# A four-layer gated layer stack in split fp16: first step in another order, one weight sum for two, the last pair by tiles, identity products ahead of the first product

## The chip, the cores and the metric

The kernel runs on one core of a Trainium2 chip. Its engines work from queues of their own and meet at semaphores: TensorE (PE) multiplies, VectorE (DVE), ScalarE (ACT) and GpSimd (POOL) work on elements, SyncE (SP) and POOL issue DMAs. The metric is the time of one execution on the device in microseconds, as the median of several.

## What is computed

x has 64 samples of 16 x 8 positions and 1024 channels, fp32. Four layers of the same form follow one another, each with its own W (1024 x 1024), b and a threshold of 0.1:

```
def layer(coeffs, W, b, threshold):
    gate = sigmoid(einsum('bcnd,ed->bcne', coeffs, W) + b)
    gated = coeffs * gate
    return where(abs(gated) < threshold, 0.0, gated)

x = x + layer(group_norm(x, G=32, eps=1e-5), W, b, threshold)     # four times
```

The group norm takes mean and variance of 32 channels over a sample's 128 positions.

## The kernel before

Channels lie on the partitions, and 512 columns (four samples) make a block; a step handles two blocks, eight steps a layer, 32 in all. The product of a step is one 2 x 2 by 2 x 2 product of quarters (A of the weights, B of the normalised x) done in seven phases of a Strassen kind, named A11_B11, A12_B21, S2_T2, S1_T1, S3_T3, S4_B22, A22_T4, where S and T are sums of quarters. Step 0 uses eight plain phases (FIRST_PHASES), since the sums of its weights aren't there yet. Weights and x are each split into two fp16 halves (`w_hi`, `w_lo`, `n_hi`, `n_lo`), and three of the four cross products are taken. A phase has four tiles (`e` 0 to 3), each twelve matmuls of 128x512 into one PSUM bank: `n_hi` by `w_hi`, `n_hi` by `w_lo`, `n_lo` by `w_hi`, four each. So step 0 has 32 tiles and a later step 28.

Who does what: DVE takes the statistics of x (L843), sums products of phases (L790), multiplies by the gate (L825), applies the threshold (L832: keep) and makes the low weights (L924) and the low half of some splits (L888; in step 0 L882). ACT normalises x (L660), rounds the high halves (`n_hi`, L677 and L683), makes the high weights (L728), the gates (L642) and the magnitudes (L650). POOL turns statistics into coefficients (L1016 to L1024), makes most `n_lo` (L1039, in step 0 L1045), the T sums, the S sums of weights (combine, L1087 to L1101), and adds x to a finished pair of output tiles with a DMA that accumulates (L1033: x from DRAM onto `gated`). SP loads x and weights and stores each pair after that DMA (L454).

Each row of weights gets a scale from the sum of its magnitudes. For that ACT reads the landed weights (sum_piece, L708), two halves per quarter `e`, each 128x1024 with an accumulator; TensorE multiplies each of the two sums, spread over 128 columns, with an identity in fp32 (spread_sums, L546), which puts the sums of all rows on each partition; DVE takes the maximum (scale_weights, L896) and works out the scale. Layer 0 does this ahead of and within its first tiles, and a later layer's four quarters are prepared two steps apart during the layer before; the products then go on after the maximum is taken.

The order of all engines is written by hand: a step has 14 slots, and tables give the slot of each job (as HIGH_WEIGHT_SLOT, FIRST_LOW_WEIGHT_SLOT, FIRST_PREP). Ahead of slot 0 there is a list for step 0. In step 0 of the kernel before, (1,0), that is the first quarter of layer 1, has its sums spread at tile (5,0), and tile (6,0) waits for its maximum. In the names, (B22,1) is pair 1 (tiles 2 and 3) of quarter B22, C11, C22, C12 and C21 are the four quarters of the output, and a pair of output tiles is a post; C21+1 in the last step is the last of all.

Of the kernel before, what the change touches and what calls it, by code (L numbers as in the profile page):

```python
# [6 lines left out]
P = 128  # L7
# [7 lines left out]
LAYERS = 4  # L15
# [5 lines left out]
W_SUM_LIMIT = 8192.0  # L21
# [70 lines left out]
SUM_WEIGHT_SLOT = [3, 4]  # L92
# [6 lines left out]
FIRST_PREP = {"load": [-SLOTS], "sum": [1, 2], "scale": [8], "combine": [13, 14, 15, 18], "high": [12, 14, 17, 21],  # L99
              "low": [13, 15, 19, 22], "store": [14, 16, 20, 23]}  # L100
PREP = {"load": [LOAD_WEIGHT_SLOT], "sum": SUM_WEIGHT_SLOT, "scale": [SCALE_WEIGHT_SLOT], "combine": COMBINE_SLOT,
# [4 lines left out]
                          (3, 4): 10, (3, 2): 11, (2, 3): 13, (3, 3): 13}  # L106
FIRST_LOW_WEIGHT_SLOT = {(0, 2): 4, (0, 3): 6, (1, 2): 7, (1, 3): 7, (0, 4): 8, (1, 4): 8, (2, 2): 11, (2, 4): 12,
                         (3, 4): 12, (3, 2): 13, (2, 3): 14, (3, 3): 14}
# [7 lines left out]
def build(nc, x_dram, w_dram, b_dram, thr_dram, w_split, out_dram):  # L116
# [6 lines left out]
    with ExitStack() as ctx:  # L123
# [20 lines left out]
        split_hi = sb("split_hi", [P, 2, QUARTER * P], F16)  # L144
        split_lo = sb("split_lo", [P, 2, QUARTER * P], F16)
# [12 lines left out]
        w_sum = sb("w_sum", [P, QUARTER, 2], F32)  # L158
# [21 lines left out]
        summed = [sem(f"summed{r}") for r in range(GATED_RING)]  # L180

# [28 lines left out]
        w_combined = sem("w_combined")  # L210
        w_hi_ready = sem("w_hi_ready")
# [97 lines left out]
        def low_count(step, phase, pair):  # L309
# [3 lines left out]
            first = len(FIRST_LOW_ON_POOL if on_pool else FIRST_LOW_ON_DVE)  # L313
            return first + len(order) * (step - 1) + order.index((phase, pair)) + 1
# [4 lines left out]
        def wait_first_low(engine, quarter, pair):  # L319
            if (quarter, pair) in FIRST_LOW_ON_POOL:  # L320
                engine.wait_ge(lo_pool, FIRST_LOW_ON_POOL[quarter, pair])
            else:
                engine.wait_ge(lo_dve, FIRST_LOW_ON_DVE[quarter, pair])
# [15 lines left out]
        def post_of(slot):  # L339
# [6 lines left out]
            if step < 1 or step >= steps or r not in POST_SLOT:  # L346
                return None
            return step, POST_SLOT[r]

# [82 lines left out]
        def _(sp):  # L432
# [50 lines left out]

            for e in range(2):
                load_x(0, e)
# [13 lines left out]
            for slot in range(-SLOTS, SLOTS * steps + 5):  # L499
# [10 lines left out]
                for phase, at in enumerate(RELOAD_SLOT):  # L510
                    done, first = divmod(slot - at, SLOTS)
                    if first == 0 and 0 <= done < steps - 1 and done % layer_steps == layer_steps - 1:
                        reload(done, phase)
            for r in range(GATED_RING):
                sp.wait_ge(stored[r], 16 * len(range(r, POSTS * steps, GATED_RING)))

        @block.tensor
        def _(pe):
            passes = [(w, n, k) for w, n in ((w_hi, n_hi), (w_lo, n_hi), (w_hi, n_lo)) for k in range(QUARTER)]

            def tile(step, phase, e):
# [3 lines left out]
                for w, n, k in passes:  # L525
# [5 lines left out]
                    if step == 1 and k == 0 and w is w_hi and n is n_hi and phase in (S2_T2, S1_T1, S3_T3, S4_B22):  # L531
                        pe.wait_ge(w_lo_ready, weights_done(0, e, {S2_T2: 2, S4_B22: 2, S3_T3: 3, S1_T1: 4}[phase]))
# [649 lines left out]
```

## Time and profile before

| | us |
|---|---|
| median of 3 runs | 2389.55 (2388.67 to 2390.37) |
| the profiled execution | 2388.63 |
| its span in the trace | 2387.0 |
| TensorE busy | 2347.9 (98%) |
| DVE, ACT, POOL busy | 1963.4 (82%), 1975.5 (83%), 1858.4 (78%) |
| mean granted clock of TensorE | 0.995 of full |

TensorE is the bound: the page's chain of work that ended last lies on it for 94% of the span. The other three engines are busy for four fifths of it and share the same slots, so their order decides only where TensorE comes to wait. A row of the trace's order of time gives the start, the duration, the engine, the line and the operation (output, then inputs), how many instructions were merged, and in brackets the idle time of the engine ahead of it and what ended that. An fp32 matmul stands in the trace as two.

### The profile page before, as it was taken

The page shows a single profiled execution, that of the slowest core. Times are in us where ns is not written, and L with a number is a line of the kernel's source. Part 1 is how long each engine was busy: PE and PEld are TensorE (multiplying, and loading weights), DVE is VectorE, ACT ScalarE, POOL GpSimd, SP SyncE. Part 2 cuts the span into 40 slices and gives each one's busy share as a digit, 9 for nine tenths or more (in the row PEclk, how much of TensorE's full clock was granted, in tenths as well). Part 3 has the DMA queues.
Part 4 walks back from the last instruction along what each step waited for, and adds up shares of the span by engine and source line. Part 5 has one row for each costly group of instructions (what it writes and reads, how often), then busy time and mean ns, then how long its engine had stood idle before and what let it go on. Part 6 is the DMA issues. An engine that isn't in the chain of part 4 may idle for free.

```text
span 2387.0 us, 32807 instructions
## 1 busy us (share of the span) xinstructions
PE 2347.9 (98%) x10864; PEld 1067.4 (45%) x10864; DVE 1963.4 (82%) x2681; ACT 1975.5 (83%) x3422; POOL 1858.4 (78%) x1401
## 2 busy tenths in 40 slices
PE   6999999999999999999999999999999999999997
PEld 3444444444444444444444444444444444444443
DVE  8887888888888888888879888888887787777764
ACT  7988988889788889888898888898887887887863
POOL 3888878888788887878878787887878877777763
PEclk9999999999999999999999999999999999999999
DMA  5667776679877688676997766777797776666755
GB/s 212 172 177 202 196 206 177 184 190 257 263 200 192 165 219 212 181 204 160 291 250 182 217 165 184 209 201 192 189 262 202 206 174 179 162 153 179 185 115 133
DMA packets 244203, 465.66 MB, mean 195 GB/s; under 512 B 16448, under 2 KB 37952, under 8 KB 244032
## 3 DMA queue, kind: packets, MB, share of 16 engines
q1 hardware_dynamic: 174400, 329.32, 39.4%
q0 software_dynamic: 69632, 134.23, 33.9%
q8 instruction: 86, 1.41, 0.2%
q14 instruction: 85, 0.70, 0.1%
HBM read 307.25 MB, written 156.24 MB: 194 GB/s over the span
## 4 chain that ended last, share of the span: by engine, by line
PE 94%; DVE 3%; POOL 1%; issue 1%; ACT 0%; DMA 0%; POOLq 0%; SPq 0%; ACTq 0%; DVEq 0%
PE banks L535 94%; DVE w_lo L924 1%; DVE stats L843 1%; DVE n L874 0%; DMA xs<-x_t 0%; PE banks L546 0%; DVE gated L825 0%; ACT banks L650 0%; DVE gated L832 0%; POOL gated L1033 0%; DVE n_lo L882 0%; DVE n_lo L888 0%; POOL n_lo L1045 0%; POOL coef_turned L1020 0%; DVE group_stats L854 0%
## 5 line engine op out<-in xcount | busy, mean ns | idle before, releaser
L535 PE MATMUL banks<-n_lo,w_hi 128*128 128x512 f16 x3472 | 891.3, 379 | 0.4 <-POOL n_lo L1039 0.4
L535 PE MATMUL banks<-n_hi,w_hi 128*128 128x512 f16 x3472 | 891.1, 379 | 0.0
L535 PE MATMUL banks<-n_hi,w_lo 128*128 128x512 f16 x3472 | 890.8, 379 | 0.0
L660 ACT ACTIVATE n<-xs,coef 128x128 f32<-128x128 f32 x2016 | 836.4, 499 | 4.7 <-DVE coef L862 4.7
L642 ACT ACTIVATE banks<-banks,bias,z_scale 128x512 f32<-128x512 f32 x512 | 361.5, 742 | 288.7 <-DVE banks L790 284.4
L535 PEld LDWEIGHTS banks<-n_lo,w_hi 128*128 128x128 f16 x3472 | 339.6, 98 | 410.3 <-POOL n_lo L1039 0.8
L535 PEld LDWEIGHTS banks<-n_hi,w_lo 128*128 128x128 f16 x3472 | 339.7, 98 | 409.5
L535 PEld LDWEIGHTS banks<-n_hi,w_hi 128*128 128x128 f16 x3472 | 339.8, 98 | 407.3
L832 DVE SCALAR_TENSOR_TENSOR gated<-banks,threshold,gated 128x1024 f32<-128x1024 f32 x256 | 328.4, 1283 | 112.3 <-ACT banks L650 108.9
L1033 POOL DMA_DIRECT2D gated<-out_t x192 | 235.5, 1226 | 224.6 <-DVE gated L832 222.0
L843 DVE BATCH_NORM_STATS2 stats<-xs 128x6 f32<-128x256 f32 x1024 | 353.9, 414 | 10.9 <-DMA xs<-x_t 5.8
L1039 POOL TENSOR_TENSOR n_lo<-t_b,n_hi 128x1024 f16<-128x1024 f32 x124 | 281.6, 2271 | 66.0 <-ACT n_hi L677 66.0
L650 ACT ACTIVATE banks<-gated 128x1024 f32<-128x1024 f32 x256 | 260.8, 1019 | 83.9 <-DVE gated L825 83.9
L825 DVE SCALAR_TENSOR_TENSOR gated<-banks,n 128x1024 f32<-128x1024 f32 x256 | 307.9, 1203 | 25.5 <-ACT banks L642 15.1
L1039 POOL TENSOR_TENSOR n_lo<-n,n_hi 128x1024 f16<-128x1024 f32 x93 | 249.6, 2684 | 0.0
L1039 POOL TENSOR_TENSOR n_lo<-t_a,n_hi 128x1024 f16<-128x1024 f32 x93 | 221.4, 2380 | 0.0
L790 DVE TENSOR_TENSOR banks<-u_sum,banks 128x1024 f32<-128x1024 f32 x124 | 151.6, 1222 | 73.6 <-PE banks L535 73.4
L677 ACT ACTIVATE n_hi<-n 128x1024 f16<-128x1024 f32 x186 | 195.3, 1051 | 2.7 <-PE banks L535 2.7
L790 DVE TENSOR_TENSOR u_sum<-u_sum,banks 128x1024 f32<-128x1024 f32 x124 | 150.3, 1212 | 36.3 <-PE banks L535 36.3
L790 DVE TENSOR_TENSOR v_sum<-u_sum,banks 128x1024 f32<-128x1024 f32 x62 | 75.6, 1220 | 125.5 <-PE banks L535 125.5
L888 DVE TENSOR_TENSOR n_lo<-n,n_hi 128x1024 f16<-128x1024 f32 x93 | 171.3, 1842 | 0.0
L1077 POOL TENSOR_TENSOR t_b<-n,t_b 128x1024 f32<-128x1024 f32 x62 | 160.2, 2584 | 14.0 <-DVE split_lo L924 14.0
(96 smaller groups left out, 1962.8 us busy)
## 6 DMA issues: line engine op xcount, KB each, us to landing
out_t<-gated SPq DMA_DIRECT2D x256, 512.0 KB, 6.0
xs<-out_t SPq DMA_DIRECT2D x192, 512.0 KB, 6.1
gated<-out_t POOLq DMA_DIRECT2D x192, 512.0 KB, 7.2
xs<-x_t SPq DMA_DIRECT2D x64, 512.0 KB, 5.8
gated<-x_t POOLq DMA_DIRECT2D x64, 512.0 KB, 7.3
landed<-w_t SPq DMA_DIRECT2D x24, 512.0 KB, 4.6
w_split<-split_hi SPq DMA_DIRECT2D x84, 128.0 KB, 4.7
w_split<-split_lo SPq DMA_DIRECT2D x84, 128.0 KB, 3.6
```

What stands on the lines that cost most here:

```text
L535: last = nc.tensor.matmul(banks[:, bank(step, phase, e // 2).start + e % 2, :], w[:, phase, e, k * P:(k + 1) * P], n[:, quarter, k, :], st ...
L642: last = nc.scalar.activation(z, z, ACT.Sigmoid, bias=bias[:, layer, QUARTER * half + e:QUARTER * half + e + 1], scale=z_scale[:, layer, e ...
L650: nc.scalar.activation(z_of(step, post), gated[:, n % GATED_RING, :, :], ACT.Abs).then_inc(magnitudes, 1)
L660: last = nc.scalar.activation(of_sample(to, s), of_sample(src, s), ACT.Identity, scale=coef[:, b % 2, 0, col:col + 1], bias=coef[:, b % 2, ...
L677: nc.scalar.activation(n_hi[:, q % N_RING, 2 * pair:2 * pair + 2, :], src, ACT.Copy).then_inc(hi_ready, 1)
L790: nc.vector.tensor_tensor(product if to is None else to[:, rows, :], saved[:, rows, :], product, ALU.add).then_inc(ready, 1)
L825: nc.vector.scalar_tensor_tensor(out=gated[:, n % GATED_RING, :, :], in0=z_of(step, post), scalar=1.0 / X_SCALE, in1=normed(post_quarter(p ...
L832: nc.vector.scalar_tensor_tensor(out=gated[:, n % GATED_RING, :, :], in0=z_of(step, post), scalar=threshold[:, layer:layer + 1], in1=gated ...
L843: last = nc.vector.bn_stats(stats[:, :, col:col + 2].rearrange("p v s -> p s v"), half)
L888: nc.vector.tensor_tensor(n_lo[:, q, rows, :], low_source(step, phase, pair), n_hi[:, q, rows, :], ALU.subtract).then_inc(lo_dve, 1)
L1033: nc.gpsimd.dma_start(gated[:, r, :, :], src[blk + c, chunk:chunk + 2].rearrange("a p n -> p a n"), accum_op=ALU.add).then_inc(summed[r], 16)
L1039: nc.gpsimd.tensor_tensor(n_lo[:, q, rows, :], low_source(step, phase, pair), n_hi[:, q, rows, :], ALU.subtract).then_inc(lo_pool, 1)
```

## The change

Four things are changed together.

1. **One sum for two.** ACT sums a quarter's weights with one operation over 128x2048 (sum_weights) in place of two over 128x1024, and spread_sums is one matmul for two. The limit of the scale is doubled accordingly.
2. **The order of the first step.** Both first pairs of x are loaded ahead of all weights. The first normalising is divided anew between ACT and DVE, by tiles in place of pairs. All eight first `n_lo` are made by POOL (five were; DVE had three). The lists and slot tables of ACT and DVE are changed; high and low weights of layer 0 count on semaphores of their own. The sums of (0,2) are spread ahead of the first product and those of (0,3) within the first tile (both behind it before); those of (1,0) at tile (5,2).
3. **Identity products.** Ahead of the first product TensorE multiplies the identity with itself eight times, in fp32, into a bank that is overwritten later.
4. **The end.** The last pair goes through the gate as two single tiles, and x for the last two pairs is loaded ahead by SP and added by POOL and DVE, not by the accumulating DMA.

```diff
-W_SUM_LIMIT = 8192.0
+W_SUM_LIMIT = 16384.0
...
-FIRST_LOW_ON_DVE = {(B11, 0): 1, (B11, 1): 2, (B21, 0): 3}
-FIRST_LOW_ON_POOL = {(B21, 1): 1, (B12, 0): 2, (B12, 1): 3, (B22, 0): 4, (B22, 1): 5}
+FIRST_NORM_ON_ACT = [(1, 0), (3, 1), (2, 0), (4, 0), (4, 1), (6, 0), (6, 1), (7, 0)]
+FIRST_NORM_ON_DVE = [(0, 0), (0, 1), (1, 1), (2, 1), (3, 0), (5, 0), (5, 1), (7, 1)]
...
+WARM_UP = 8
...
-SUM_WEIGHT_SLOT = [3, 4]
+SUM_WEIGHT_SLOT = 4
...
-FIRST_PREP = {"load": [-SLOTS], "sum": [1, 2], "scale": [8], "combine": [13, 14, 15, 18], "high": [12, 14, 17, 21],
+FIRST_PREP = {"load": [-SLOTS], "sum": [1], "scale": [7], "combine": [13, 14, 15, 18], "high": [12, 14, 17, 21],
...
+            def load_last_x(pair):
+                xp = 8 * steps + pair
+                before, k = divmod(xp - X_RING, 8)
+                wait_normed(sp, before, *pair_order(before)[k])
+                src, blk = x_of(LAST)
+                chunk, c = post_chunk(C21 + pair)
+                sp.dma_start(xs[:, last_x(pair), :, :], src[blk + c, chunk:chunk + 2].rearrange("a p n -> p a n"))\
+                    .then_inc(x_loaded[last_x(pair)], 16)
...
+            load_x(0, 0)
+            load_x(0, 1)
             for e in range(2):
-                load_x(0, e)
                 load_piece(0, e, 0)
                 load_piece(0, e, 1)
...
+                if slot == SLOTS * LAST + 6:
+                    load_last_x(0)
+                    load_last_x(1)
...
+            store_last_tile(0)
+            store_last_tile(1)
...
-                pe.wait_ge(w_summed, 2 * n + 2)
-                for h in range(2):
-                    last = nc.tensor.matmul(spread_bank(layer, e)[:, h * P:(h + 1) * P],
-                                            w_sum[:, e, h:h + 1].to_broadcast([P, P]), identity[:],
-                                            start=True, stop=True)
-                last.then_inc(w_spread, 1)
+                pe.wait_ge(w_summed, n + 1)
+                nc.tensor.matmul(spread_bank(layer, e)[:, 0:P], w_sum[:, e:e + 1].to_broadcast([P, P]), identity[:],
+                                 start=True, stop=True).then_inc(w_spread, 1)
...
+                    if (i, e, k) == (0, 0, 0) and w is w_lo:
+                        spread_sums(0, 3)
...
             spread_sums(0, 0)
             spread_sums(0, 1)
+
+            pe.wait_ge(w_summed, 2)
+            for _ in range(WARM_UP):
+                nc.tensor.matmul(banks[:, 2 * QUARTER - 1, 0:P], identity[:], identity[:], start=True, stop=True)
+            spread_sums(0, 2)
...
-                    if (i, e) == (5, 0):
+                    if (i, e) == (5, 2):
                         pe.wait_ge(kept, nth(0, C21) + 1)
                         spread_sums(1, 0)
...
-                    if (i, e) == (0, 0):
-                        spread_sums(0, 2)
-                        spread_sums(0, 3)
...
+                    pieces, dump = first_landing[e][:], w_hi[:, 2 * (e // 2):2 * (e // 2) + 4, 2 + e % 2, :]
+                else:
+                    pieces, dump = landed[:].rearrange("p h a n -> p (h a) n"), w_parts[:].rearrange("p h a n -> p (h a) n")
+                nc.scalar.activation(dump, pieces, ACT.Abs, accum_out=w_sum[:, e:e + 1]).then_inc(w_summed, 1)
...
+            last_sum(1)
+            for i in range(2):
+                last_gating(i)
+            for i in range(2):
+                last_keep(i)
+
+            dve.wait_ge(last_kept, 2)
+            dve.wait_ge(x_loaded[last_x(1)], 16 * ((8 * steps + 1) // X_RING + 1))
+            nc.vector.tensor_tensor(gated[:, last_ring, 1, :], gated[:, last_ring, 1, :], xs[:, last_x(1), 1, :],
+                                    ALU.add).then_inc(last_tiles[1], 1)
...
+                if (step, post) == (LAST, C21):
+                    pool.wait_ge(x_loaded[last_x(0)], 16 * (8 * steps // X_RING + 1))
+                    nc.gpsimd.tensor_tensor(gated[:, r, :, :], gated[:, r, :, :], xs[:, last_x(0), :, :], ALU.add)\
+                        .then_inc(last_added, 1)
+                    return
...
             coefficients(0)
+            first_low_part(B11, 0)
+            first_low_part(B11, 1)
             coefficients(1)
+            first_low_part(B21, 0)
             first_low_part(B21, 1)
...
+            nc.gpsimd.tensor_tensor(gated[:, last_ring, 0, :], gated[:, last_ring, 0, :], xs[:, last_x(1), 0, :],
+                                    ALU.add).then_inc(last_tiles[0], 1)
```

The functions last_sum, last_gate, last_gating, last_magnitude and last_keep do for one tile of the last pair what sum_c21, gate, gating, magnitude and keep do for a pair.

ACT's queue from its table load to the first `n_hi` splits and on, before (`t_a`, `t_b`, `u_sum` and `v_sum` hold the landed weights of quarters 0 to 3):

```order
L708 ACT_TABLE_LOAD
L708 ACTIVATE w_hi,w_sum<-t_a 128x2x512
L708 ACTIVATE w_lo,w_sum<-t_a 128x2x512
L708 ACTIVATE w_hi,w_sum<-t_b 128x2x512
L708 ACTIVATE w_lo,w_sum<-t_b 128x2x512
L728 ACTIVATE w_hi<-t_a,w_scale 128x2x512
L660 ACTIVATE n<-xs,coef 128x128 x8
L683 ACTIVATE n_hi<-n 128x1024 x2
L728 ACTIVATE w_hi<-t_b,w_scale 128x2x512
L708 ACTIVATE w_hi,w_sum<-u_sum 128x2x512
L708 ACTIVATE w_lo,w_sum<-u_sum 128x2x512
```

and now:

```order
L769 ACT_TABLE_LOAD
L769 ACTIVATE w_hi,w_sum<-t_a 128x4x512
L716 ACTIVATE n<-xs,coef 128x128 x4
L769 ACTIVATE w_hi,w_sum<-t_b 128x4x512
L739 ACTIVATE n_hi<-n 128x1024 x2
L769 ACTIVATE w_hi,w_sum<-u_sum 128x4x512
L788 ACTIVATE w_hi<-t_a,w_scale 128x2x512
L769 ACTIVATE w_hi,w_sum<-v_sum 128x4x512
L788 ACTIVATE w_hi<-t_b,w_scale 128x2x512
```

The first `n_hi` moved ahead of the first high weights, which now stand behind the third sum.

DVE's queue in the later half of step 0, around the maximum of (1,0), before:

```order
L825 SCALAR_TENSOR_TENSOR gated<-banks,n 128x1024
L832 SCALAR_TENSOR_TENSOR gated<-banks,threshold,gated 128x1024
L924 SCALAR_TENSOR_TENSOR w_lo<-t_b,w_scale,w_hi 128x2x512
L924 SCALAR_TENSOR_TENSOR w_lo<-t_b,w_scale,w_hi 128x512
L843 BN_STATS stats<-xs 128x2x3 x4
L849 STREAM_TRANSPOSE stats_turned<-stats 128x96
L854 BN_AGGR group_stats<-stats_turned 128x2
L896 TENSOR_REDUCE w_max<-banks 128x1
L899 TENSOR_SCALAR w_max<-w_max 128x1
```

and now:

```order
L908 SCALAR_TENSOR_TENSOR gated<-banks,n 128x1024
L915 SCALAR_TENSOR_TENSOR gated<-banks,threshold,gated 128x1024
L976 TENSOR_REDUCE w_max<-banks 128x1
L979 TENSOR_SCALAR w_max<-w_max 128x1
L982 RECIPROCAL w_inv<-w_max 128x1
L985 TENSOR_SCALAR w_scale<-w_inv 128x1
L988 RECIPROCAL w_unscale<-w_scale 128x1
L990 TENSOR_SCALAR z_scale<-w_unscale 128x1
L1004 SCALAR_TENSOR_TENSOR w_lo<-t_b,w_scale,w_hi 128x2x512
```

The maximum moved ahead of the two low weights and the statistics.

DVE's queue at its end, before:

```order
L790 TENSOR_TENSOR banks<-u_sum,banks 128x1024
L832 SCALAR_TENSOR_TENSOR gated<-banks,threshold,gated 128x1024
L825 SCALAR_TENSOR_TENSOR gated<-banks,n 128x1024
L832 SCALAR_TENSOR_TENSOR gated<-banks,threshold,gated 128x1024
```

and now:

```order
L908 SCALAR_TENSOR_TENSOR gated<-banks,n 128x1024
L887 TENSOR_TENSOR banks<-u_sum,banks 128x512
L915 SCALAR_TENSOR_TENSOR gated<-banks,threshold,gated 128x1024
L887 TENSOR_TENSOR banks<-u_sum,banks 128x512
L892 SCALAR_TENSOR_TENSOR gated<-banks,n 128x512 x2
L898 SCALAR_TENSOR_TENSOR gated<-banks,threshold,gated 128x512 x2
L1102 TENSOR_TENSOR gated<-gated,xs 128x512
```

The last pair's operations are half as wide, the first sum stands ahead of the keep of the pair before, and an add is new.

## Rows read from the trace of the kernel before

**Rows 1.** Windows: from:to, length, busy us (instructions) per engine, TensorE clock, DMA

```profile
0.00:60.00 60.00, 41.37 (x165) 18.75 (x166) 50.16 (x127) 42.64 (x70) 20.19 (x31) 0.94 0.58 211
60.00:120.00 60.00, 57.01 (x259) 25.64 (x258) 49.69 (x74) 54.19 (x102) 49.37 (x44) 0.97 0.69 171
120.00:2340.00 2220.00, 2219.64 (x10307) 1009.67 (x10305) 1837.99 (x2460) 1862.00 (x3232) 1777.33 (x1320) 1.00 0.74 197
32.00:34.00 2.00, 2.00 (x6) 0.75 (x5) 2.00 (x7) 2.00 (x3) 0.09 (x1) 0.50 0.44 96
```

**Rows 2.** Order of time, TensorE, at the first products

```profile
17.89 1.98 PE L563 MATMUL banks<-n_hi,w_hi 128*128 128x512 f16 x4 [4.04 <-ACT n_hi L683]
...
24.58 1.03 PE L563 MATMUL banks<-n_hi,w_hi 128*128 128x512 f16 x4
...
31.16 1.89 PE L563 MATMUL banks<-n_hi,w_lo 128*128 128x512 f16 x4 [2.96 <-DVE w_lo L924]
```

**Rows 3.** Order of time, TensorE, second half of step 0 and on

```profile
81.99 1.03 PE L563 MATMUL banks<-n_lo,w_hi 128*128 128x512 f16 x4
...
93.78 1.02 PE L563 MATMUL banks<-n_hi,w_hi 128*128 128x512 f16 x4 [3.00 <-issue]
...
116.19 1.03 PE L535 MATMUL banks<-n_hi,w_hi 128*128 128x512 f16 x4
...
129.23 0.60 PE L535 MATMUL banks<-n_lo,w_hi 128*128 128x512 f16 x2 [0.36 <-POOL n_lo L1039]
```

**Rows 4.** Chain of waits: start, duration, what; two pieces in the middle

```profile
656.93 0.44 PE banks L546 x4
657.38 145.04 PE banks L535 x672
```

**Rows 5.** Order of time, DVE

```profile
8.88 1.41 DVE L843 BATCH_NORM_STATS2 stats<-xs 128x6 f32<-128x256 f32 x4 [2.46 <-DMA xs<-x_t]
...
86.59 4.48 DVE L924 SCALAR_TENSOR_TENSOR w_lo<-t_b,w_scale,w_hi 128x1024 f16<-128x1024 f32 x2
...
93.32 0.36 DVE L896 TENSOR_REDUCE w_max<-banks 128x1 f32<-128x256 f32 x1
```

**Rows 6.** Order of time, TensorE and DVE, at the end

```profile
2368.86 1.03 PE L535 MATMUL banks<-n_lo,w_hi 128*128 128x512 f16 x4
2369.99 1.23 DVE L790 TENSOR_TENSOR banks<-u_sum,banks 128x1024 f32<-128x1024 f32 x1 [1.24 <-PE banks L535]
2371.13 1.28 DVE L832 SCALAR_TENSOR_TENSOR gated<-banks,threshold,gated 128x1024 f32<-128x1024 f32 x1
```

**Rows 7.** By source: accumulating DMAs (first), stores (last two), 2370 to the end

```profile
L1033 POOL DMA_DIRECT2D gated<-out_t x3: 1203/1203/1206, 2367.5 to 2376.8; - x3
...
L454 SPq DMA_DIRECT2D out_t<-gated x4: 372/372/373, 2370.4 to 2383.6; - x4
...
DMA to landing us min/median/max: 2.8/4.8/6.3
```

**Rows 8.** Order of time, ACT

```profile
6.23 1.06 ACT L708 ACTIVATE w_hi<-t_a 128x1024 f16<-128x1024 f32 x1 [3.24 <-DMA t_a<-w_t]
7.19 0.19 ACT L708 ACTIVATION_READ_ACCUMULATOR w_hi<-t_a 128x1 f32 x1
...
12.49 1.13 ACT L728 ACTIVATE w_hi<-t_a,w_scale 128x1024 f16<-128x1024 f32 x1
```

**Rows 9.** Order of time, POOL

```profile
44.32 4.64 POOL L1087 TENSOR_TENSOR t_a<-t_a 128x512 f32<-128x512 f32 x1 [1.74 <-DVE w_lo L924]
49.04 1.27 POOL L1091 TENSOR_TENSOR t_a<-t_a 128x512 f32<-128x512 f32 x1
...
79.17 2.14 POOL L1045 TENSOR_TENSOR n_lo<-n,n_hi 128x1024 f16<-128x1024 f32 x1
...
93.50 0.18 POOL L1016 TENSOR_TENSOR group_stats<-group_stats,eps 128x1 f32<-128x1 f32 x1 [3.02 <-DVE group_stats L854]
...
117.25 1.10 POOL L1016 TENSOR_TENSOR group_stats<-group_stats,eps 128x1 f32<-128x1 f32 x1 [2.70 <-DVE group_stats L854]
```

More of the change, by code:

```diff
@@ L180, in build @@
         summed = [sem(f"summed{r}") for r in range(GATED_RING)]
+        last_added = sem("last_added")
+        last_products_added = sem("last_products_added")
+        last_gates = sem("last_gates")
+        last_gated = sem("last_gated")
+        last_magnitudes = sem("last_magnitudes")
+        last_kept = sem("last_kept")
+        last_tiles = [sem(f"last_tile{i}") for i in range(2)]
         stats_ready = sem("stats_ready")
@@ L262, in wait_normed @@
             if step > 0:
-                engine.wait_ge(normed_act, 8 + 16 * (step - 1) + 2 * j + 2)
-            elif j % 2 == 0:
-                engine.wait_ge(normed_act, j + 2)
-            else:
-                engine.wait_ge(normed_dve, j + 1)
+                engine.wait_ge(normed_act, len(FIRST_NORM_ON_ACT) + 16 * (step - 1) + 2 * j + 2)
+            else:
+                on_act, on_dve = ([order.index((j, c)) + 1 for c in range(2) if (j, c) in order]
+                                  for order in (FIRST_NORM_ON_ACT, FIRST_NORM_ON_DVE))
+                if on_act:
+                    engine.wait_ge(normed_act, max(on_act))
+                if on_dve:
+                    engine.wait_ge(normed_dve, max(on_dve))
         def bank(step, phase, pair):
@@ L312, in low_count @@
             order = [q for q in itertools.product(range(PHASES), range(2)) if (q in LOW_ON_POOL) == on_pool]
-            first = len(FIRST_LOW_ON_POOL if on_pool else FIRST_LOW_ON_DVE)
-            return first + len(order) * (step - 1) + order.index((phase, pair)) + 1
+            return (8 if on_pool else 0) + len(order) * (step - 1) + order.index((phase, pair)) + 1
         def wait_low(engine, step, phase, pair):
@@ L319, in wait_first_low @@
         def wait_first_low(engine, quarter, pair):
[L320 to L323, printed above, removed]
+            engine.wait_ge(lo_pool, first_split_pair(quarter, pair))
         def low_source(step, phase, pair):
@@ L345, in post_of, with last_x @@
                 step, r = step - 1, SLOTS
-            if step < 1 or step >= steps or r not in POST_SLOT:
+            if step < 1 or step >= steps or r not in POST_SLOT or (step, POST_SLOT[r]) == LAST_PAIR:
                 return None
             return step, POST_SLOT[r]
+        LAST = steps - 1
+        LAST_PAIR = (LAST, C21 + 1)
+        last_ring = (POSTS * steps - 1) % GATED_RING
+        def last_x(pair):
+            return (8 * steps + pair) % X_RING
         def norms_of(slot):
@@ L958, in _ @@
             aggregate(3)
-            spread_coef(2)
-            normalise_pair(5)
-            for e in range(QUARTER):
-                low_weights(0, e, 1)
+            low_weights(0, 1, 1)
+            low_weights(0, 2, 1)
             spread_coef(3)
-            normalise_pair(7)
+            normalise(7, 1)
+            low_weights(0, 3, 1)
             for slot in range(-SLOTS, SLOTS * steps + 2):
@@ L982, in _ @@
                         sum_c21(step, 0)
-                if r == 0 and step > 1:
+                if r == 0 and 1 < step < steps:
                     sum_c21(step - 1, 1)
+                if slot == SLOTS * steps:
+                    last_sum(0)
                 done = post_of(slot - 1)
```

200 lines of the change are left out of this document (122 added, 78 removed).

## The prediction

> **What bounds the kernel now.** I read the windows first. TensorE is idle for 18.6 us up to 60 and for 3.0 from 60 to 120; from there to 2340 it is busy for 2219.64 of 2220.00 us [rows 1]. So a faster or slower engine in the middle is worth nothing unless TensorE comes to wait, and there are three places to win: the head up to the end of step 0, instructions that TensorE itself loses, and the tail behind its last product. The profiled execution took 2388.63 us, 0.92 less than the median of 2389.55; I sum against the former and add 0.92.
>
> The head. TensorE's first product starts at 17.89 and step 1 at 116.19 [rows 2, 3]. Step 0 has 32 tiles of twelve 128x512 matmuls. The chain gives the price of a tile at full clock: 672 matmuls, 56 tiles, in 145.04 us, so 2.59 each [rows 4]; 32 make 82.9. It took 98.3, so 15.4 us are lost. The first tile, at the lower clock, and two pairs of weight sums end at 24.58, 6.69 us for 2.59 of work: 4.1 [rows 2]. Ahead of 31.16 it waits 2.96 for the low weights of DVE. Ahead of 93.78 it waits 3.00, and the last eight tiles from there to 116.19 take 22.4 for 20.7: 1.7 [rows 2, 3]. One more pair of sums is 0.4, by [rows 4]. What is left of the 15.4, 3.2, is half clock behind 31.16: .50 in 32:34 [rows 1].
>
> The 3.00 us are named "issue", but the trace shows what is waited for: the maximum of the first later weight sum runs on DVE at 93.32 for 0.36 us, and TensorE starts at 93.78. On DVE it stands behind two products of low weights that took 4.48 us together [rows 5].
>
> The tail. TensorE ends at 2369.89 (2368.86 + 1.03). The last pair's chain over DVE and ACT reaches the accumulating DMA of POOL at 2376.8, and its store is issued at 2383.6 and lands 2.8 us later [rows 6, 7]. With the span's end at 2387.0, 17.1 us pass without a product.
>
> **Part by part. One weight sum for two.** ACT's operation over 128x2048 is new; one over 128x1024 takes 1.06 and 0.19 for the accumulator [rows 8], so I take 2.3 by doubling the first, 0.2 less than the two it replaces, off the path. On TensorE one of two fp32 matmuls goes. In the middle the two take 0.44 us of the path [rows 4]; one is worth 0.22, and 11 such places lie behind step 0: **2.4 us**, all on the path, since TensorE waits for nothing there (bounds 2.2 to 2.6).
>
> **The start.** The second load lands at 6.23 (weights), the fourth at 8.88 (x) [rows 5, 8]: 1.32 us each. After the change both x come ahead of all weights, and ACT does the first sum, four normalise operations, the second sum, two n_hi, the third sum, then the first high weights. The third sum waits for the tenth load, 8.88 + 6 x 1.32 = 16.8; with 2.3 of sum and 1.13 of high weights [rows 8] the first product starts at about **20.0**, 2.1 later than now (bounds 18.5 to 21.5). What goes is the stall ahead of 31.16, as low weights come earlier on DVE and no n_lo stands ahead of them; its half clock; and most of the 1.5 us of sums in the first tile.
>
> Eight identity products are 16 matmuls in a trace, as a fp32 one leaves two. No row has them; the nearest is a pair of sums, four matmuls of the same size, with 0.44 at full clock [rows 4]: 16 take 1.8, or 3.5 at half clock. They start once the second sum is done, about 14.4, and ACT's third sum and high weights hide them up to 20.0; with that cover gone they would cost up to 3.5, and at the least nothing, which I take.
>
> Whether they raise the clock: the group at 17.89 stood behind 4.04 us of idle and took 1.98 where the one at 24.58 took 1.03 [rows 2]; now the gap is filled to within 1.5 us. Gain 0 to 2.6, I take 2. The Trainium skill ("TensorE: Matmul & The Clock Gate", "What's actually happening") says that the throttled clock is the default state and that activity releases it; the row at 17.89 agrees, and by that rule the gain would be nearly the full 2.6.
>
> **n_lo on POOL.** All eight first n_lo are POOL's now: three more at 2.14 [rows 9], 6.4 us, put where POOL idles (20.19 of 60 us busy, [rows 1]). But they end in a queue: the last, that of (B22,1), ended at 81.31 (79.17 + 2.14) and TensorE used it at 82.4, the third matmul of the group at 81.99: 1.1 us of slack [rows 3, 9]. TensorE's lead ends there. POOL is busy with combines and coefficients ahead of it; I let it come forward by 0 to 2.4 us. TensorE, up to 8 us early by its own sum, goes on some 2 us early (bounds 0 to 3.5), and the rest of its gain is spent in this wait.
>
> **The maximum.** In DVE's new order it stands ahead of the two low weights at 86.59 [rows 5]: it can run there, 4 us ahead of the need at 90.8. The 3.00 and the 1.7 of half clock go, 4.7 us (bounds 1.7, if the wait on POOL lowers the clock in their stead, to 4.8). So step 0 ends at about 109.4, 6.8 early.
>
> **Step 1** takes part of it back. At 129.23 TensorE already waits 0.36 for an n_lo of POOL [rows 3], so it keeps only what POOL comes forward. POOL idles 3.02 us ahead of 93.50 and 2.70 ahead of 117.25, both for statistics of DVE [rows 9], with smaller gaps some 8.7 between 90 and 127, and DVE has two low weights moved behind the statistics that end the second gap. I take half: **4.5 us of lead** survive (bounds 2.5 to 8).
>
> **The tail.** The last pair goes tile by tile, and its x, loaded early, is added by DVE and POOL. Behind TensorE's end DVE has the keep of the pair ahead, 1.28; the five steps of the last pair, 6.8 us from 2369.99 to 2376.8, are half as long for a tile, 3.4; the add is half of 1.23, hand-offs 0.3 more; a store of half the size takes at most 2.8, and 0.6 remain to the span's end [rows 6, 7]: 9.0. POOL's way (2.14 for the pair ahead, 1.27 for the other tile [rows 9]) ends within a us of it. I take 9.7, as the stores share a queue: **7.4 us** of 17.1 go (bounds 5 to 8.3). The two loads of x wait on SP for a free buffer; the stores behind them have most of a step.
>
> Sum: 4.5 + 2.4 + 7.4 = 14.3; 2388.63 - 14.3 + 0.92 is **2375**.
>
> **Rivals.** *All lead is given back.* POOL's work in step 1 doesn't come forward, since its gaps end with other engines' work. For it: TensorE waits for POOL there today. Gain 2.4 + 7.4, time 2379.7.
>
> *POOL moves along.* Its gaps are all for DVE, and DVE gets free of the 4.48 us. Then nearly the whole head comes out: 20.0 + 82.9 + 0.9 of sums is 103.8, 12.4 early, 2367 at the least; with 8 kept 2371.7.
>
> *Stores limit the tail.* The accumulating DMA that starts at 2367.5 stays; if it takes 6.0 as the last one's 6.8 suggests, and its store the 6.3 that one of four took [rows 7], it lands at 2379.8, 10 us behind TensorE, and the last stores may queue behind it. Gain 3.5 in place of 7.4: 2379; with the first rival 2383.6.
>
> *Slower: DVE shuts POOL out in step 0.* The same kind of combine took 1.27 at 49.04 and 4.64 at 44.32, beside four low weights of DVE [rows 9]. If each of the eight n_lo were drawn out by those 3.4 us, the last would end 27 us later, at 108; TensorE would lose 26 there, and 2388.6 + 26 - 4.7 - 9.8 + 0.9 is 2401. It decides from where POOL's queue is 16 us late. Against it: four low weights in a row stand nowhere in DVE's new order up to there, and the n_lo at 79.17 took 2.14. The Trainium skill ("SBUF — State Buffer", "Who interferes with whom") says that a VectorE instruction with two SBUF inputs and a GpSimd one that reads SBUF shut each other out, and that the order of issue decides who blocks; low weights are such instructions, and the row at 44.32 agrees.
>
> *The identity products don't raise the clock.* That costs up to 2.6 at the head, but TensorE waits for (B22,1) anyway: within 0.5 of the forecast, and part of it. So is the long ACT sum: it puts 2.3 us in one slot where 1.25 stood, and what a delay of 1 us could cost once is below 1 us.
>
> **Chances.** Forecast (2372 to 2378) 0.58; lead given back 0.15; POOL moves along 0.13; stores 0.08; stores and lead given back 0.04; POOL shut out 0.02. The range 2369 to 2381.5 leaves out the last two and the far half of "moves along". 0.2%, about what a measurement of this kernel can tell from no change, is 4.8 us: faster is below 2384.8, slower above 2394.3. Only POOL shut out is slower, 0.02; the double rival lies at the edge and goes to the same, 0.04; faster 0.94.
>
> **What would show it.** First product near 20, its group of four in about 1.03; no wait for low weights up to 50; one wait on POOL's n_lo near 80, none near 93; step 1 from about 109; waits on POOL's n_lo of some 2 us between 125 and 160; 0.22 less at each later sum; 9 to 10 us from the last product to the end. I am wrong if step 1 takes back nothing or all of the lead, or if the end isn't set by one of the last two tiles.

## The result, and the profile after

The changed kernel takes 2383.23 us (median of 9, 2382.72 to 2384.61) against 2388.67 of the kernel before beside it (9 runs); the ratio is 0.9975, with an interval of 0.9967 to 0.9984. That is 0.23% faster: 5.4 us, where 14.3 were forecast, and outside the range of 2369 to 2381.5. The profiled execution has a span of 2381.5 us, 5.5 less than before.

The windows of TensorE (the columns are those of [rows 1]):

```profile
0.00:60.00 60.00, 41.80 (x188) 20.91 (x189) 48.13 (x124) 42.03 (x62) 24.65 (x34) 1.00 0.60 211
60.00:120.00 60.00, 57.25 (x259) 25.68 (x258) 48.67 (x75) 54.14 (x101) 50.87 (x45) 0.97 0.72 183
120.00:2340.00 2220.00, 2214.11 (x10260) 1004.83 (x10259) 1833.79 (x2459) 1859.75 (x3209) 1775.15 (x1319) 1.00 0.75 197
```

The third line is the surprise. From 120 to 2340 TensorE was idle for 0.36 us before [rows 1]; now it is idle for 5.9. The three waits of step 1 below are nearly all of it.

TensorE in order of time, at the first products:

```profile
16.03 3.62 PE L618 MATMUL banks<-identity 128*128 128x128 f32 x16
...
20.36 1.07 PE L606 MATMUL banks<-n_hi,w_hi 128*128 128x512 f16 x4 [0.28 <-ACT w_hi L788]
...
35.47 0.60 PE L606 MATMUL banks<-n_lo,w_hi 128*128 128x512 f16 x2 [0.31 <-POOL n_lo L1146]
...
53.99 1.04 PE L606 MATMUL banks<-n_hi,w_lo 128*128 128x512 f16 x4 [1.51 <-DVE w_lo L1004]
```

Against [rows 2]: the first product starts at 20.36, 2.5 us later than at 17.89, but its group of four takes 1.07 in place of 1.98. The eight identity products (16 records) took 3.62 us under ACT's work. The wait of 2.96 for low weights at 31.16 is gone; one of 1.51 has come at 53.99.

TensorE later on, with every wait from 80 us to the end of step 1, and the group behind the two long ones:

```profile
81.51 0.67 PE L606 MATMUL banks<-n_lo,w_hi 128*128 128x512 f16 x2 [2.75 <-POOL n_lo L1146]
81.98 1.91 PE L606 MATMUL banks<-n_hi,w_hi 128*128 128x512 f16 x4
...
112.35 1.03 PE L579 MATMUL banks<-n_hi,w_hi 128*128 128x512 f16 x4
...
128.84 1.04 PE L579 MATMUL banks<-n_hi,w_hi 128*128 128x512 f16 x4 [0.79 <-DVE gated L915]
...
139.88 1.01 PE L579 MATMUL banks<-n_lo,w_hi 128*128 128x512 f16 x2 [3.52 <-POOL n_lo L1140]
140.68 1.91 PE L579 MATMUL banks<-n_hi,w_hi 128*128 128x512 f16 x4
...
163.94 0.61 PE L579 MATMUL banks<-n_lo,w_hi 128*128 128x512 f16 x2 [1.47 <-POOL n_lo L1140]
```

Against [rows 3]: the wait of 3.00 at 93.78 is gone, but one of 2.75 for POOL's n_lo of (B22,1) stands at 81.51, with half clock behind it (1.91 for a group; the granted clock is 0.50 in 82:84, the lower of the two levels, 1.2 of 2.4 GHz). Step 1 starts at 112.35, 3.8 us earlier than at 116.19. Then step 1 waits for 0.79, 3.52 and 1.47 us, and behind 139.88 the clock falls once more (0.50 in 140:142). Before, it waited for 0.36 there.

The chain of waits in the middle of the kernel (start, duration, what):

```profile
659.89 0.22 PE banks L589 x2
660.11 145.04 PE banks L579 x672
```

One sum takes 0.22 where two took 0.44 [rows 4], and the 56 tiles behind it the same 145.04.

The end, in order of time, all engines:

```profile
2370.38 1.03 PE L579 MATMUL banks<-n_lo,w_hi 128*128 128x512 f16 x4
...
2375.51 1.27 POOL L1255 TENSOR_TENSOR gated<-gated,xs 128x512 f32<-128x512 f32 x1 [0.42 <-DVE gated L898]
2376.22 1.10 DVE L1102 TENSOR_TENSOR gated<-gated,xs 128x512 f32<-128x512 f32 x1
2376.80 1.40 SPq L481 DMA_DIRECT2D out_t<-gated  x2
```

The last product ends at 2371.41; 10.1 us later the span ends, where it was 17.1 [rows 6, 7]. But TensorE itself ends 1.5 us later than before (2369.89), although the sums gave it 2.4. So up to the end of step 1 it lost 3.9 us net: step 0 handed over a lead of 3.8, and step 1 took 7.8, of which 5.8 are the three waits and some 1.7 the half clock behind 139.88.

Where step 1 loses is seen on DVE and POOL. DVE of the changed kernel, in order of time:

```profile
121.13 4.13 DVE L1004 SCALAR_TENSOR_TENSOR w_lo<-u_sum,w_scale,w_hi 128x512 f16<-128x512 f32 x1
125.19 1.21 DVE L908 SCALAR_TENSOR_TENSOR gated<-banks,n 128x1024 f32<-128x1024 f32 x1
...
146.73 4.34 DVE L1004 SCALAR_TENSOR_TENSOR w_lo<-v_sum,w_scale,w_hi 128x512 f16<-128x512 f32 x1
151.00 1.21 DVE L908 SCALAR_TENSOR_TENSOR gated<-banks,n 128x1024 f32<-128x1024 f32 x1
```

POOL of the same stretch:

```profile
120.92 1.72 POOL L1192 TENSOR_TENSOR landed<-landed 128x512 f32<-128x512 f32 x1
122.30 2.41 POOL L1140 TENSOR_TENSOR n_lo<-n,n_hi 128x1024 f16<-128x1024 f32 x1
129.08 1.20 POOL L1134 DMA_DIRECT2D gated<-x_t  x1 [4.37 <-DVE gated L915]
...
137.16 2.67 POOL L1140 TENSOR_TENSOR n_lo<-t_b,n_hi 128x1024 f16<-128x1024 f32 x1
...
146.51 1.71 POOL L1202 TENSOR_TENSOR landed<-landed 128x512 f32<-128x512 f32 x1
147.90 2.61 POOL L1171 TENSOR_TENSOR t_a<-n 128x1024 f32<-128x1024 f32 x1
154.88 1.20 POOL L1134 DMA_DIRECT2D gated<-x_t  x1 [4.37 <-DVE gated L915]
```

At 121.13 DVE starts a low weight of 128x512 that takes 4.13 us, while POOL runs a combine and an n_lo back to back until 124.7. At 146.73 another takes 4.34, beside a combine and a T sum that end at 150.5. An operation of DVE that is drawn out like this beside POOL's is called locked out below. Behind each on DVE stands the gating of an output pair (125.19, 151.00), behind that ACT's magnitude and DVE's keep, and for the keep POOL waits with its accumulating DMA: twice 4.37 us, with every n_lo of that time queued behind it. The n_lo that starts at 137.16 is what TensorE waits for at 139.88.

In the kernel before POOL itself stood still there:

```profile
125.81 1.27 POOL L1091 TENSOR_TENSOR landed<-landed 128x512 f32<-128x512 f32 x1 [1.38 <-DVE w_lo L924]
...
129.46 1.20 POOL L1033 DMA_DIRECT2D gated<-x_t  x1 [0.29 <-DVE gated L832]
...
136.57 2.13 POOL L1039 TENSOR_TENSOR n_lo<-t_b,n_hi 128x1024 f16<-128x1024 f32 x1
```

Its combine of the first quarter of layer 1 counted on the same semaphore as the low weights of layer 0, and so it waited until those were made; the last two, (2,3) and (3,3), took 0.74 each, at 124.25 and 124.91. The wait for the keep was 0.29. The change gave layer 0 semaphores of its own, and moved the low weight (3,3) from slot 14 to 18, away from (2,3), which stayed in 14. So the two that are locked out now are (2,3) at 121.13 and (3,3) at 146.73. The n_lo of 137.16 ends at 139.83, 1.1 later than the same one before (136.57 + 2.13), although step 1 starts 3.8 earlier.

### The profile page after: what moved, and what is told of

Read it like the earlier page. It is cut to its first block, busy times and chain, and to the rows that moved or that the text cites. A ratio compares the mean times of both kernels' runs of the same rounds, so it can differ in the third digit from the quotient of the medians.

```text
span 2381.5 us, 32738 instructions
## 1 busy us (share of the span) xinstructions
PE 2344.6 (98%) x10848; PEld 1065.5 (45%) x10848; DVE 1958.6 (82%) x2682; ACT 1972.6 (83%) x3391; POOL 1863.4 (78%) x1404
## 4 chain that ended last, share of the span: by engine, by line
PE 92%; DVE 3%; POOL 1%; DMA 1%; issue 1%; ACT 1%; SPq 0%; DVEq 0%; ACTq 0%; POOLq 0%
PE banks L579 91%; PE banks L606 1%; DVE w_lo L1004 1%; DMA xs<-out_t 1%; DVE stats L926 0%; DMA u_sum<-w_t 0%; POOL n_lo L1146 0%; DVE gated L908 0%; DVE n L960 0%; DVE n_lo L968 0%; ACT banks L695 0%; POOL n_lo L1140 0%; DVE gated L915 0%; POOL coef_turned L1116 0%; POOL group_stats L1112 0%
## 5 line engine op out<-in xcount | busy, mean ns | idle before, releaser
L1140 POOL TENSOR_TENSOR n_lo<-t_a,n_hi 128x1024 f16<-128x1024 f32 x93 | 221.7, 2383 | 0.0
L853 DVE TENSOR_TENSOR u_sum<-u_sum,banks 128x1024 f32<-128x1024 f32 x124 | 150.5, 1213 | 41.8 <-PE banks L579 41.8
```

Source lines behind the costliest of these rows:

```text
L853: nc.vector.tensor_tensor(product if to is None else to[:, rows, :], saved[:, rows, :], product, ALU.add).then_inc(ready, 1)
L1140: nc.gpsimd.tensor_tensor(n_lo[:, q, rows, :], low_source(step, phase, pair), n_hi[:, q, rows, :], ALU.subtract).then_inc(lo_pool, 1)
```

## The experiments

Theory A: the two low weights, locked out by POOL, hold back the gatings behind them, and that is why step 1 gives back more than its lead. Theory B, the rival "all lead is given back": POOL's own queue takes it, whatever DVE does. All runs are compared with 2388.4 to 2389.0 of the kernel before, and with 2383.23 of the changed one. A later run is an edit of the changed kernel, where nothing else is said.

**1. The gating ahead of the low weights.**

```diff
                 for part in first_in_slot(slot, FIRST_LOW_WEIGHT_SLOT):
-                    low_weights(0, *part)
...
                 if post:
                     gating(*post)
+                for part in held if step >= 1 else []:
+                    low_weights(0, *part)
```

> The changed kernel, but from step 1 on DVE issues a slot's gating ahead of layer 0's low weights (same work, another order). Theory A (two low weights of 128x512 on DVE, drawn out to 4.1 and 4.3 us beside POOL's work at 121 and 147, hold back the gating behind them, so the keep and POOL's accumulating DMA come late and n_lo behind that): POOL's two idle stretches of 4.37 us ahead of that DMA shrink to about 1, TensorE's waits after 120 (5.8 us) fall below 2, their half clock (2.0) goes, and the time is 2376 to 2378. Theory B (POOL's own queue in step 1 takes the lead back, whatever DVE does): the waits after 120 stay at 4 to 6 us and the time at 2383 within 1.

It took 2379.45 us (2378.77 to 2379.79), 3.8 less than the changed kernel, ratio to before 0.9964 (0.9951 to 0.9976). On DVE the low weights are still locked out, now with nothing in a hurry behind them; on POOL the wait for the keep is cut in half in the first place, and by a quarter in the second. DVE, then POOL, in order of time:

```profile
122.25 3.00 DVE L1004 SCALAR_TENSOR_TENSOR w_lo<-u_sum,w_scale,w_hi 128x512 f16<-128x512 f32 x1
...
145.40 3.23 DVE L1004 SCALAR_TENSOR_TENSOR w_lo<-v_sum,w_scale,w_hi 128x512 f16<-128x512 f32 x1
```

```profile
126.74 1.20 POOL L1137 DMA_DIRECT2D gated<-x_t  x1 [2.05 <-DVE gated L915]
...
151.25 1.20 POOL L1137 DMA_DIRECT2D gated<-x_t  x1 [3.18 <-DVE gated L915]
```

TensorE's waits after 120 went from 5.8 to 3.8 us, where A expected less than 2, and the half clock there is gone. The direction is A's, and B falls, as the time is over 3 us below its 2383; but the gain is short of A's 2376 to 2378, as POOL's waits didn't shrink to 1.

**2. POOL waits for the low weight again.**

```diff
                     pool.wait_ge(first_lo_ready if layer == 0 else w_lo_ready, weights_done(layer, e, 0))
+                    if (layer, e) == (1, 0):
+                        pool.wait_ge(first_lo_ready, weights_done(0, 2, 3))
```

> The changed kernel, with one wait of the kernel before put back: POOL's second combine of (1,0) waits until the low weights (2,3) of layer 0 are made (the separate semaphores had dropped that). Theory A with its finer part (POOL, free of that wait, runs combine and n_lo back to back and so locks DVE's low weight out at 121): that low weight takes under 1.5 us in place of 4.13, the gating behind it comes some 3 us earlier, the wait of 3.52 at 139.88 falls below 1.5 and the time is 2378 to 2381; the later lock-out at 147 stays. Theory B: POOL is later by what it waits, and the time is 2383 to 2385.

2379.66 us (2379.25 to 2379.85), ratio 0.9965 (0.9952 to 0.9977). One added wait on POOL makes the kernel 3.6 us faster. DVE, in order of time:

```profile
121.08 0.74 DVE L1004 SCALAR_TENSOR_TENSOR w_lo<-u_sum,w_scale,w_hi 128x512 f16<-128x512 f32 x1
121.74 1.21 DVE L908 SCALAR_TENSOR_TENSOR gated<-banks,n 128x1024 f32<-128x1024 f32 x1
...
143.29 4.35 DVE L1004 SCALAR_TENSOR_TENSOR w_lo<-v_sum,w_scale,w_hi 128x512 f16<-128x512 f32 x1
```

The same low weight takes 0.74 in place of 4.13, and the gating starts at 121.74 in place of 125.19. POOL, in order of time, pays 0.73 of idle time for it and saves 4.1 of the 4.37 at the first DMA:

```profile
122.00 1.26 POOL L1194 TENSOR_TENSOR landed<-landed 128x512 f32<-128x512 f32 x1 [0.73 <-DVE w_lo L1004]
...
125.63 1.20 POOL L1134 DMA_DIRECT2D gated<-x_t  x1 [0.27 <-DVE gated L915]
```
The second lock-out (143.29, 4.35 us) is untouched, as expected. This shows the first lock-out and its cost.

**3. No identity products.** `WARM_UP = 0`.

> The changed kernel without the eight identity products. Theory (the first wait for POOL's n_lo of (B22,1), 2.75 us at 81.51, swallows what the head gains): the first groups of four take 1.7 to 2.0 us and the first tile ends 1.5 to 2.6 us later, that wait shrinks by as much, and the time is 2383.2 within 0.7. Rival (the identity products carry through to the end): 2384.7 to 2386.

2382.81 us (2382.36 to 2383.16): 0.4 below the changed kernel, whose own runs span 1.9. TensorE, in order of time:

```profile
20.32 1.86 PE L606 MATMUL banks<-n_hi,w_hi 128*128 128x512 f16 x4 [0.27 <-ACT w_hi L788]
...
22.71 1.34 PE L606 MATMUL banks<-n_hi,w_lo 128*128 128x512 f16 x4
...
35.41 0.60 PE L606 MATMUL banks<-n_lo,w_hi 128*128 128x512 f16 x2 [0.31 <-POOL n_lo L1146]
...
81.45 1.03 PE L606 MATMUL banks<-n_lo,w_hi 128*128 128x512 f16 x2 [2.75 <-POOL n_lo L1146]
```

The first groups take 1.86 and 1.34 us, so the products do raise the rate, by 1.1 us over two groups. By how much differs from run to run: the first group takes from 1.02 (run 6) to 1.61 (run 4) with them, and 1.86 in both runs without (3 and 10). It is worth nothing to the kernel. The time is as expected, but not the way: the wait for (B22,1) did not shrink, it is 2.75 in both. The gain is gone by 35.4 already: there TensorE waits for an n_lo of POOL, until 35.47 with the products and 35.41 without.

**4. The n_lo of (B22,1) on DVE**, behind the gating of slot 5 (POOL's list without it, counts moved by one).

```diff
+                if slot == 5:
+                    first_low_part(B22, 1)
```

> The changed kernel with one of the eight first n_lo, that of (B22,1), on DVE behind the gating of slot 5. Theory A (step 1 gives back whatever lead it is handed, since DVE's and POOL's order there sets the time): the wait of 2.75 us near 81 and the half clock behind it (1.9) go, step 0 ends at 107 to 109 in place of 112.35, TensorE's waits after 120 grow by about as much, and the time is 2383 within 1.5. Rival (a lead at the end of step 0 is carried to the end): 2378 to 2380.

2381.66 us (2381.43 to 2382.57). The wait near 81 is gone, and the clock stays at 1.00 from 60 to 120; but TensorE now waits 1.80 for another n_lo of DVE at 111.22, and 1.21, 0.88, 3.51 and 0.34 us after 120. Step 1 starts at 107.53, 4.8 us earlier than in the changed kernel, and 1.6 of them reached the end: A's 2383 within 1.5 holds at its edge, and the rival is out. But A had the waits after 120 grow by what step 0 won, and they are 5.9 us against 5.8. The wait at 111.22 is the new one, and its cause is another lock-out, of 4.55 us here, which the changed kernel has too; there TensorE comes too late to wait for it:

```profile
107.99 4.53 DVE L968 TENSOR_TENSOR n_lo<-n,n_hi 128x1024 f16<-128x1024 f32 x1
```

In the kernel before, the n_lo of this place took 1.21, at 108.58. So a lead out of step 0 is worth little as long as the lock-outs stand.

**5. The first two edits together.**

> The changed kernel with both edits of the first two runs: POOL's combine waits for the low weights (2,3) again, and from step 1 on the gating goes ahead of layer 0's low weights. Theory A (one lock-out at 121 and one at 147, each holding back a gating): both gatings come early, POOL's idle times of 4.37 are gone, TensorE waits under 1.5 us after 120, and the time is 2376 to 2378, below either edit alone (2379.5). Rival (the edits cure the same thing, and what is left is POOL's own queue): 2379 to 2380.

2378.26 us (2377.89 to 2378.64): 1.2 below the better of the two. The time lies between A's 2376 to 2378 and the rival's 2379 to 2380, so this run decides for neither. TensorE still waits 1.58 and 1.15 us after 120, more than the 1.5 in all that A expected, and POOL's second wait is 3.18 still. The two edits gain less together than the sum of their parts: both cure the first lock-out, and the second is cured only in part.

**6. The low weight (3,3) back in its old slot**, with POOL's combine waiting for it too.

```diff
-                          (2, 3): 13, (3, 2): 15, (3, 4): 16, (3, 3): 17}
+                          (2, 3): 13, (3, 3): 13, (3, 2): 15, (3, 4): 16}
...
-                         (2, 3): 14, (3, 2): 16, (3, 4): 17, (3, 3): 18}
+                         (2, 3): 14, (3, 3): 14, (3, 2): 16, (3, 4): 17}
...
+                    if (layer, e) == (1, 0):
+                        pool.wait_ge(first_lo_ready, weights_done(0, 3, 3))
```

> The changed kernel, with the high and low weights (3,3) of layer 0 back in slots 13 and 14, as in the kernel before, and POOL's combine waiting for them: so the low weight that took 4.34 us at 147 is made at 121 in the shadow of that wait. Theory A: it takes under 1 us, the gating at 151 comes 3 to 4 us earlier, TensorE's waits after 120 sum to under 2 us, and the time is 2376 to 2378. Rival (moving work in front of POOL's wait costs POOL what it saves later): 2379 to 2381.

2377.13 us (2376.86 to 2377.80), ratio 0.9952 (0.9940 to 0.9965): 6.1 below the changed kernel. DVE, in order of time, and TensorE's waits (line, for whom, us, times, longest):

```profile
121.69 0.74 DVE L1004 SCALAR_TENSOR_TENSOR w_lo<-u_sum,w_scale,w_hi 128x512 f16<-128x512 f32 x1
122.36 0.74 DVE L1004 SCALAR_TENSOR_TENSOR w_lo<-v_sum,w_scale,w_hi 128x512 f16<-128x512 f32 x1
123.02 1.21 DVE L908 SCALAR_TENSOR_TENSOR gated<-banks,n 128x1024 f32<-128x1024 f32 x1
```

```profile
PE banks L579 <- POOL n_lo L1140: 1.6, 2, 1.1
```

Two low weights at 0.74 each, both made while POOL waits 1.41 us, and the waits after 120 fall from 5.8 to 1.6 us with no half clock. With both lock-outs out of the way, 6.1 us are back of the 7.8 that step 1 took. With run 2 this bears A out: with POOL kept off, the same two low weights take their 0.74, and the loss in step 1 goes.

**7. Runs 4 and 6 together.**

> The kernel of the run before with the n_lo of (B22,1) on DVE as well, so that no wait of 2.75 us stands near 81. Theory A (the lead reaches the end once the lock-outs in step 1 are gone): another 1.5 to 4 us, 2373 to 2376. Rival (POOL's n_lo in step 1 is at its limit, with 0.5 us of slack where it ran freely): 2376.5 to 2378, TensorE's waits in step 1 grown by what was won in step 0.

2376.65 us (2375.66 to 2377.62), 0.5 below run 6 and within its spread. TensorE doesn't wait near 81, but 1.81 us at 111.23, for DVE's n_lo, which is locked out as in run 4 (4.54 us), and 2.59 us at 124.79, for POOL's n_lo, with half clock behind it. The rival's time holds: what is won in step 0 does not reach the end. Its reason, POOL's n_lo at its limit, accounts for the second wait alone.

**8. The old end.** The changed kernel with the end of the kernel before.

> The changed kernel with the end of the kernel before: the last pair goes as a pair, and both last pairs get their x by the accumulating DMA. Theory (the 10.1 us behind the last product in place of 17.1 are the new end's doing, all on the path): 7.0 us more, 2390.2 within 0.7, with 17 us behind the last product. Rival (part of the 7.0 is an accident of how the DMAs of this profile fell): 2387 to 2389.

2389.92 us (2389.22 to 2391.13): 6.7 more. The new end is worth what the profile showed, and without it the other changes together are no gain: 1.0008 of the kernel before (0.9998 to 1.0017).

**9. POOL's first two combines in its idle stretch** (on top of run 6), beside DVE's statistics.

```diff
-FIRST_COMBINE_SLOT = {(0, 0): 0, (0, 1): 0,
+FIRST_COMBINE_SLOT = {(0, 0): -99, (0, 1): -99,
...
             coefficients(2)
+            pool.wait_ge(normed_dve, FIRST_NORM_ON_DVE.index((5, 1)) + 1)
+            combine(0, 0, 0)
+            combine(0, 0, 1)
             coefficients(3)
```

> The kernel of the sixth run (low weights (3,3) early), with POOL's first two combines moved into its idle stretch ahead of the fourth coefficients, beside DVE's statistics (40.6 to 43.3), so that at 48 only one POOL operation, an n_lo, stands beside DVE's normalising. Theory C (POOL's n_lo of (B22,1) didn't come forward since DVE sets POOL's pace up to 57, and DVE lost 3.6 us there to POOL's own combines): the four normalise operations at 48 take some 2.5 in place of 4.7, the low weight at 52.66 and POOL's coefficients at 57.64 come about 2 us earlier, the wait of 1.51 near 54 goes, the n_lo that ended at 81.46 ends at 79 to 80, step 0 ends 1 to 3 us earlier, and the time is 2375 to 2376.5. Rival (POOL's queue from 60 on is full by itself): that n_lo stays within 0.5 of 81.5 and the time at 2377.

2375.46 us (2375.28 to 2375.99), ratio 0.9943 (0.9930 to 0.9955), 1.7 below run 6 and the fastest of all. It answers why POOL's n_lo of (B22,1) didn't come forward in step 0. DVE of the changed kernel, then of this one:

```profile
48.04 4.70 DVE L960 TENSOR_SCALAR n<-xs,coef 128x128 f32<-128x128 f32 x4
...
56.98 0.59 DVE L937 BATCH_NORM_AGGREGATE group_stats<-stats_turned 128x2 f32<-128x96 f32 x1
```

```profile
47.88 2.63 DVE L960 TENSOR_SCALAR n<-xs,coef 128x128 f32<-128x128 f32 x4
...
54.74 0.59 DVE L937 BATCH_NORM_AGGREGATE group_stats<-stats_turned 128x2 f32<-128x96 f32 x1
```

Four normalise operations took 4.70 us beside POOL's two combines and an n_lo, and take 2.63 beside the n_lo alone. DVE's statistics, which POOL waits for at 57.64, come 2.2 earlier, POOL's n_lo of (B22,1) ends at 80.0 in place of 81.5, the wait of 1.51 at 53.99 is gone, and step 1 starts at 110.92. Theory C, that DVE sets POOL's pace there and is held up by POOL's own combines, holds.

**10. Run 6 without identity products.**

> The kernel of the sixth run (low weights (3,3) early) without the eight identity products. Theory (the wait for POOL's n_lo of (B22,1) swallows the head's gain even with step 1 mended): 2377 within 0.7. Rival (identity products are worth their 1.5 to 2.6 us once step 1 carries a lead): 2378.5 to 2379.7.

2376.80 us (2376.56 to 2377.81), the same as run 6 with them. They are worth nothing here either, with step 1 mended; the wait at 35.4 is there too.

**11. Each weight sum's matmul twice.** As a measure of the sums alone.

> The changed kernel with each weight sum's matmul done twice, so that TensorE loses at 11 places behind step 0 what it lost before the change. Theory (0.22 us each, all on the path): 2.4 us more, 2385.6 within 0.5. Rival (part of it hidden by waits elsewhere): 2383.3 to 2384.5.

2385.70 us (2385.23 to 2385.87): 2.5 more, as expected.

## Why the prediction missed

By the terms of its sum (4.5 + 2.4 + 7.4 = 14.3; measured, -3.9 + 2.4 + 7.0 = 5.5):

- **The sums, 2.4: right.** 0.22 at each of 11 places; run 11 gives 2.5.
- **The tail, 7.4: right to 0.4.** 10.1 us in place of 17.1 is 7.0; run 8 gives 6.7. Its chain went as written, with the stores of the single tiles last; two pieces were longer (DVE's add 1.10 where 0.6 was taken, and 4.2 from its end to the end of the span where 3.4 was), and the 0.7 allowed for the shared queue covered about half of that.
- **The head, 4.5 us of lead: wrong in sign, -3.9.** Here are its steps.
  - The first product at 20.0: it came at 20.36. The number is near in part by luck: ACT's third sum started at 17.19 behind ACT's own n_hi, not behind a load at 16.8, and took 1.9 where 2.3 was taken. The identity products, 1.8 to 3.5 us under ACT's work, took 3.62 there. The first group ran at 1.07; other runs with them have up to 1.61. No part of this reached the end (runs 3 and 10).
  - No wait for low weights up to 50: so it was, but one of 1.51 came at 53.99, behind the four normalise operations that run 9 frees.
  - The maximum moved ahead on DVE: it ran at 86.74, where the row of 86.59 was named, and the 3.00 us near 93 are gone. Right.
  - (B22,1): "I let it come forward by 0 to 2.4 us". It ended at 81.46, 0.15 later than before. So TensorE went on 0.9 early, not 2, and the lower clock behind the wait cost 1.7 us, which the bound of the maximum had allowed for but the value taken had not. Step 0 ended 3.8 early in place of 6.8. The size was off by 3. Run 9 shows what was overlooked: up to 57 POOL's pace is set by DVE, and DVE is held up by POOL's own combines.
  - **Step 1: "it keeps only what POOL comes forward ... I take half". This is the step that failed.** Of the lead, 4.5 us were to survive (bounds 2.5 to 8); step 1 took 7.8, all of the 3.8 that reached it and 3.9 more, so the prediction's own sign of being wrong came true. The step asked how far POOL could come forward, between nothing and 8.7 us, and so had a floor at nothing. POOL went backwards: the n_lo that TensorE waits for at 139.88 came 1.1 later than before. The prediction named two low weights that moved behind the statistics as a help to POOL; those ran at 131.20 and 137.10 and did no harm. It didn't ask what would run beside the other two, (2,3) in its old slot and (3,3) in its new one: two POOL operations back to back, which lock them out, and behind each of them a gating. And it doesn't speak of the two semaphores in place of one; they took away a wait of POOL that kept its operations off DVE's (run 2: putting it back wins 3.6).
  - A row that the prediction used had shown such a lock-out. Of the 4.48 us of two low weights at 86.59 [rows 5], which it took as a price that DVE gets free of, the first took 3.82, beside POOL's combines at 86.37 and 87.61; the same size took 1.27 at 42.97.
- Of the rivals, the double one, stores and lead given back, came nearest, with 2383.6 against 2383.23. That is luck: its store term, 3.5, did not happen (the tail gave 7.0), and the two errors cancel. "All lead is given back", 2379.7, is right that POOL's gaps end with other engines' work, but it too has a floor at nothing, and in run 6, with the same work on POOL, the time is 2377. The rival "DVE shuts POOL out" had the right kind of thing in the wrong direction and place: POOL shut DVE out, in step 1, and POOL then waited for what DVE had queued behind. The rule of the Trainium skill that I cited there ("SBUF — State Buffer", "Who interferes with whom": the two shut each other out, and the order of issue decides who blocks) fits these rows, and I applied it to one side only. The same low weight takes 0.74 us where POOL waits (run 2) and 4.13 against POOL.

With the lock-outs mended (run 6) the kernel takes 2377.1, inside the forecast's 2372 to 2378; the term that the prediction lacked is worth these 6.1 us. Run 9's 2375.5 is nearer to the forecast, but it has an edit that the change doesn't have, so it doesn't speak for the prediction.

## What to carry to other kernels

When a change lifts a wait, ask what the freed engine will now run, and beside whom: a wait that looks needless can be what keeps two engines out of each other's way, and a lead handed on to a stretch without slack may end as a loss. For an operation that is moved, look at what stands behind it in its own queue and who waits for that, since a low weight that nobody needs soon can delay a gating that everybody needs now. And let a term's range reach below nothing unless a row excludes a loss.

## What the runs showed of the hardware

An operation of DVE can be shut out for longer than one POOL operation lasts, by two or three that follow one another. The low weight of 121.13 outlasts both the combine at 120.92 and the n_lo at 122.30 of POOL, and takes 4.13 us in place of 0.74; the n_lo of 107.99 outlasts two of POOL's and takes 4.53 in place of 1.21; four normalise operations at 48.04 outlast three and take 4.70, where eight take 2.14 at 38.52. But it is not always so. In the kernel before, a low weight of 128x512 at 109.71 ended after 2.85 us, at 112.56: it outlasted POOL's T sum (108.53 to 112.01) but not the n_lo that followed at 111.98 and ran to 114.55. What decides between the two is not shown.

TensorE's first products run at half rate in the kernel before (1.98 for a group, [rows 2]) and without identity products (1.86, run 3), while the clock column of the windows reads 1.00 there (16:24 in the kernel before). The windows of run 3:

```profile
20.00:22.00 2.00, 1.73 (x5) 0.44 (x4) 1.76 (x3) 2.00 (x4) 1.92 (x3) 1.00 1.08 368
22.00:24.00 2.00, 2.00 (x8) 1.13 (x8) 1.61 (x7) 2.00 (x3) 0.86 (x3) 1.00 1.07 392
```

So at the start the rows' durations tell the rate, and that column doesn't.
